# Two graph layers on one core: another order of splits, feature steps, row sums and chunk finishes, and similarity rows written negated in one pass

## The chip, the cores and the metric

The kernel runs on one core of a Trainium2 chip. The engines named below are PE (TensorE, matrix products into PSUM), DVE (VectorE), ACT (ScalarE), POOL (GpSimd) and SP (SyncE, which issues the large loads). The metric is the time of one execution on the device, in microseconds. The kernel before took 990.97, 993.94 and 993.89 us in three runs, a median of 993.89 us.

## The reference

Two layers work on 4096 nodes with 128 features and one dense-stored 4096 x 4096 adjacency matrix. Cut to what is computed:

```python
h = max(layernorm(x), 0)
A1 = alpha * adj;  A1[i, i] += 1 - alpha
x = x + relu(((1 / A1.sum(1))[:, None] * A1 @ h) @ W.T + b)

h = max(layernorm(x), 0)
d = 1 / sqrt(adj.sum(1))
z = leaky_relu((d[:, None] * (adj @ (d[:, None] * h))) @ W1 + b1, 0.1)
d2 = max(sq[:, None] + sq[None, :] - 2 * z @ z.T, 0)      # sq = sum(z * z, -1)
S = exp(-sqrt(d2 + 1e-10) / 2), kept only for the 4 nearest nodes of a row
A2 = S + adj
d = 1 / sqrt(A2.sum(1))
x = x + (d[:, None] * (A2 @ (d[:, None] * h))) @ W2 + b2
```

## The kernel before, in words

The adjacency matrix is read in blocks of 512 x 512 floats (1 MB; chunk r of rows, group s of columns), each laid in one of four slots of a ring in SBUF. SP loads block n into slot n % 4 once the engines that read block n - 4 have counted it off.

**First sweep.** 64 blocks, chunk after chunk. PE multiplies each block with the features of layer one (`plain`, 4 f32 products). DVE adds every block to a running row sum (`row_sums`, line 788). When chunk r - 1 is complete, its end is worked off during stage r, the eight blocks of chunk r: DVE mixes the product (`mix`, line 806), PE multiplies by W and transposes the row sums (`finish1` on PE), DVE turns them into the degrees, the new `x_sb` and its variance (`finish1_a`, `finish1_b`, up to line 843), POOL takes a power (-1/2, line 1041), DVE forms the bias (`finish1_c`, line 848), ACT writes the features of layer two (`features`, lines 579 to 586) and DVE their low part (`finish1_d`, line 854).

Stage r therefore already has the features of layer two for groups s < r. Its last r blocks (here "shared", the first 8 - r are "alone") are multiplied with both sets of features. For that the block is split: ACT rounds it (`upper`, line 594, into `a_hi`), DVE subtracts (`lower`, line 794, into `a_lo`), and PE multiplies the two parts (`in_parts`, lines 359, 361, 368). The parts have two buffers, so `upper` of a shared block waits until PE has done the shared block two before it. `keep_part` (ACT, line 605) copies a partial product out of PSUM, `round_fa` (line 599) and `lower_fa` (line 860) split the features of layer one in the same way.

**Second sweep.** 36 blocks (64 to 99) that were not multiplied with the second features yet, each in parts. Chunk by chunk DVE takes the product (`product2`, lines 897 and 900), PE multiplies by W1 (`weigh2`), DVE makes z (`leaky`), PE transposes it (`turn_z`), ACT and DVE split it (`upper_z`, `lower_z`), PE sums the squares (`sum_squares`), ACT and DVE split the norms (`upper_norm`, `lower_norm`). `squares` on ACT (line 625) gives sq per node.

**Search.** For each of 32 tiles of 128 nodes PE makes four pairs of 512-column products (`pair`, line 462: z times z minus half the norms); ACT writes them as a row of 4096 squared distances (`row_pair`, line 660: Relu, scale -2, bias sq), then reads each half row and writes it back negated (`negate`, line 668). DVE finds the eight largest and their places (lines 966 and 968). Two rows are in flight: ACT may write row t when DVE has searched row t - 2. Every four tiles DVE writes `dist_in` (line 973), POOL takes the root, ACT the exponential, and the degrees and scaled features `feat_c` follow.

**Third sweep.** PE multiplies the blocks with `feat_c`, POOL gathers the near rows (line 1091), ACT scales them, DVE adds, and the result is stored.

Every engine works off its own list in the order in which the code is written; semaphores are the only ties. So an instruction that waits holds up all that stands behind it on its engine.

Of the kernel before, what the change touches and what calls it, by code (L numbers as in the profile page):

```python
# [50 lines left out]
def graph_layers(nc, x_d, at_d, alpha_d, wt_d, b_d, w1_d, b1_d, w2_d, b2_d, ident_d, out_d, u_d):  # L51
# [27 lines left out]
    with ExitStack() as ctx:  # L79
# [147 lines left out]
        row_ready = sem("row_ready")  # L227
# [104 lines left out]
        def _(pe):  # L332
# [793 lines left out]
```

## Time and profile before

| | us |
|---|---|
| runs | 990.97, 993.94, 993.89 |
| the profiled execution | 992.04 |
| its span, first to last instruction | 990.3 |
| PE busy | 907.2 (92%) |
| DVE busy | 716.4 (72%) |
| ACT busy | 502.2 (51%) |
| POOL busy | 214.3 (22%) |

The profile's page gives for each engine the time in which an instruction ran. PE's share is no measure of how near it is to its peak, because products are pipelined and their ends are modelled. The chain that ended last runs through DVE for 32% of the span, PE 26%, DVE's sequencer 14%, POOL 13%, ACT 6%; 8% is issue. As it passes from engine to engine, a single share says little, and the stages have to be read one by one.

### The profile page before, as it was taken

To read this page: it belongs to the slowest core of one execution; us is meant where nothing else is said; L and a number is where in the kernel's file an instruction comes from. 1 tells how busy PE (TensorE), PEld (TensorE's weight loads), DVE (VectorE), ACT (ScalarE), POOL (GpSimd) and SP (SyncE) were. 2 spreads that over 40 slices of the span, in tenths; PEclk is the share of its full clock that TensorE was granted. 3 is DMA by queue.
4 is the path that set the end of the run, shared out by engine and by line. 5 is a ranking of instruction groups with operands and counts; after the bars stand their busy time and mean duration, and the time that the engine had idled before them with its cause. 6 is when DMAs were issued, how large, how long until landed. Compare 5 with 4: busy or idle time off the path is not lost.

```text
span 990.3 us, 9055 instructions
## 1 busy us (share of the span) xinstructions
PE 907.2 (92%) x3266; PEld 600.8 (61%) x3266; DVE 716.4 (72%) x664; ACT 502.2 (51%) x623; POOL 214.3 (22%) x210
## 2 busy tenths in 40 slices
PE   6999998969696969999768899999999999999995
PEld 3555565657575747777556667777777644444443
DVE  6799998878777857999468999999999920111112
ACT  4323133141423345777468888988898703222222
POOL 3000000000101010000000022022022047777773
PEclk9999998989898979999989999999999999999998
DMA  9876665545353557878500023223223379999992
GB/s 335 296 282 260 225 239 208 178 167 200 135 187 117 185 204 285 306 302 316 181 1 0 1 54 75 52 66 75 59 58 74 66 244 352 343 335 356 347 350 70
DMA packets 44397, 187.71 MB, mean 190 GB/s; under 512 B 5568, under 2 KB 14656, under 8 KB 25408
## 3 DMA queue, kind: packets, MB, share of 16 engines
q1 hardware_dynamic: 34240, 174.08, 51.0%
q0 software_dynamic: 4736, 10.49, 3.3%
q10 hardware_dynamic: 5376, 2.56, 0.9%
q8 instruction: 26, 0.43, 0.2%
q14 instruction: 19, 0.16, 0.0%
HBM read 182.91 MB, written 4.19 MB: 189 GB/s over the span
## 4 chain that ended last, share of the span: by engine, by line
DVE 32%; PE 26%; DVEq 14%; POOL 13%; issue 8%; ACT 6%; DMA 1%; ACTq 0%; POOLq 0%
POOL gathered L1091 12%; DVE idx L968 10%; DVEq L967 7%; DVE top L966 7%; PE psum L368 6%; PE psum L359 6%; PE psum L361 6%; DVE acc L788 5%; PE psum L347 4%; DVEq L971 4%; DVE a_lo L794 3%; ACT a_hi L594 3%; PE psum L462 2%; DVEq L781 1%; ACT h L579 1%
## 5 line engine op out<-in xcount | busy, mean ns | idle before, releaser
L794 DVE TENSOR_TENSOR a_lo<-ring,a_hi 128x2048 fp32r<-128x2048 f32 x64 | 146.3, 2288 | 42.2 <-ACT a_hi L594 41.8
L594 ACT ACTIVATE a_hi<-ring 128x2048 fp32r<-128x2048 f32 x64 | 121.8, 1912 | 97.3 <-PE psum L368 90.3
L347 PE MATMUL psum<-ring,feat_c 128*128 128x512 f32 x384 | 167.3, 592 | 0.0
L660 ACT ACTIVATE rows<-psum,sq_col 128x1024 f32<-128x1024 f32 x128 | 138.9, 1108 | 43.0 <-PE psum L462 25.9
L966 DVE MAX8 top<-rows 128x8 f32<-128x4096 f32 x32 | 141.4, 4419 | 11.5 <-ACT rows L668 10.1
L968 DVE FIND_INDEX8 idx<-top,rows 128x8 uint32<-128x4096 f32 x32 | 141.4, 4420 | 0.0
L788 DVE TENSOR_TENSOR acc<-acc,ring 128x2048 f32<-128x2048 f32 x56 | 130.3, 2327 | 5.2
L1091 POOL DMA_INDIRECT gathered<-scaled_features,idx_now x128 | 122.7, 959 | 43.9 <-issue 37.6
L347 PE MATMUL psum<-ring,feat_a 128*128 128x512 f32 x288 | 129.3, 601 | 0.0
L668 ACT ACTIVATE rows<-rows 128x2048 f32<-128x2048 f32 x64 | 122.7, 1917 | 5.4 <-issue 0.4
L347 PEld LDWEIGHTS psum<-ring,feat_c 128*128 128x128 f32 x384 | 72.0, 190 | 86.2 <-issue 85.6
L359 PE MATMUL psum<-a_hi,feat_b_hi 128*128 128x512 f32 x256 | 107.7, 421 | 8.4 <-ACT a_hi L594 6.2
L462 PE MATMUL psum<-z_norm,pick 128*128 128x512 f32 x256 | 94.4, 450 | 16.1 <-ACT rows L660 13.8
L361 PE MATMUL psum<-a_hi,feat_b_lo 128*128 128x512 f32 x256 | 103.5, 404 | 0.0
L347 PEld LDWEIGHTS psum<-ring,feat_a 128*128 128x128 f32 x288 | 54.6, 193 | 61.3 <-issue 60.8
L368 PE MATMUL psum<-a_lo,feat_b_hi 128*128 128x512 f32 x256 | 84.5, 399 | 4.7 <-DVE a_lo L794 4.7
L1041 POOL TENSOR_TENSOR pow_out<-pow_in,neg_half 128x8 f32<-128x8 f32 x8 | 19.0, 2376 | 294.6 <-DVE pow_in L843 294.6
L725 ACT ACTIVATE gathered<-gathered,sim 128x128 f32<-128x128 f32 x128 | 40.4, 390 | 83.0 <-DMA gathered<-scaled_features,idx_now 83.0
L462 PE MATMUL psum<-z_hi 128*128 128x512 f32 x256 | 81.2, 399 | 0.0
L462 PE MATMUL psum<-z_hi,z_lo 128*128 128x512 f32 x256 | 80.8, 397 | 0.0
L462 PE MATMUL psum<-z_lo,z_hi 128*128 128x512 f32 x256 | 80.6, 396 | 0.0
L462 PEld LDWEIGHTS psum<-z_norm,pick 128*128 128x128 f32 x256 | 47.4, 192 | 42.7 <-ACT rows L660 22.0
(109 smaller groups left out, 1020.9 us busy)
## 6 DMA issues: line engine op xcount, KB each, us to landing
ring<-in_at SPq DMA_DIRECT2D x148, 1024.0 KB, 5.0
early_tiles<-in_at SPq DMA_DIRECT2D x32, 512.0 KB, 5.0
x_sb<-in_x SPq DMA_DIRECT2D x8, 256.0 KB, 8.1
scaled_features<-feat_c POOLq DMA_DIRECT2D x8, 256.0 KB, 2.9
gathered<-scaled_features,idx_now POOLq DMA_INDIRECT x128, 5.4
out<-out_sb ACTq DMA_DIRECT2D x8, 256.0 KB, 6.4
b_row<-in_b ACTq DMA_DIRECT2D x3, 64.0 KB, 9.3
w<-in_w ACTq DMA_DIRECT2D x2, 64.0 KB, 9.8
```

What stands on the lines that cost most here:

```text
L347: last = nc.tensor.matmul(psum[:, bank, :], feat[:, s * K + k, :], slot(n)[:, k, :], start=(first and k == 0), stop=(final and k == K - 1))
L359: nc.tensor.matmul(psum[:, bank, :], hi(s, k), a_parts2[0][:, m % 2, k, :], start=(first and k == 0), stop=False)
L361: nc.tensor.matmul(psum[:, bank, :], lo(s, k), a_parts2[0][:, m % 2, k, :], start=False, stop=False)
L368: last = nc.tensor.matmul(psum[:, bank, :], hi(s, k), a_parts2[1][:, m % 2, k, :], start=False, stop=(final and k == K - 1))
L462: last = nc.tensor.matmul(psum[:, BANK_PAIRS + 2 * (at % 2) + b, :], lhs, cols(rhs, 2 * q + b), start=(m == 0), stop=(m == len(parts) - 1))
L594: nc.scalar.activation(a_parts2[0][:, m % 2], slot(n), ACT.Copy).then_inc(hi_ready, 1)
L660: nc.scalar.activation(rows[:, t % 2, q * 2 * CHUNK:(q + 1) * 2 * CHUNK], psum[:, BANK_PAIRS + 2 * (at % 2):BANK_PAIRS + 2 * (at % 2) + 2, ...
L788: nc.vector.tensor_tensor(a, a, r, ALU.add).then_inc(dve_blocks, 1)
L794: return nc.vector.tensor_tensor(a_parts2[1][:, m % 2], slot(n), a_parts2[0][:, m % 2].bitcast(F32), ALU.subtract)
L966: nc.vector.max(top8[:, k, :], rows[:, t % 2, :])
L968: nc.vector.max_index(idx8[:, k, :], top8[:, k, :], rows[:, t % 2, :]).then_inc(row_free, 1)
L1091: nc.gpsimd.indirect_dma_start(out=gathered[at][:, m, :], out_offset=None, in_=u_d, in_offset=bass.IndirectOffsetOnAxis(ap=idx_now[:, at, ...
```

## The change

The lists of ACT, DVE and PE are written in another order from the first shared blocks to the first tiles of the search; the rows are written negated at once, by Identity with scale 2 and a bias of minus sq (a new small tile `neg_sq`), in place of Relu and `negate`; the clamp at zero moves to DVE, where `dist_in` is now written by two instructions. The core of the diff:

```diff
+UPPER_AHEAD = (0, 0, 0, 0, 1, 2, 2, 3)
 ...
 # PE
-                if n < SECOND_AT:
+                if n <= SECOND_AT:
                     pe.wait_ge(lo_ready, m + 1)
-            finish1(CHUNKS - 1)
             for i, (r, s) in enumerate(SECOND):
 ...
                 in_parts(n, ((k % 2, fb_hi_at, fb_lo_at, s == r, s == CHUNKS - 1),))
+                if i == 0:
+                    finish1(CHUNKS - 1)
 ...
+            turn_z(CHUNKS - 2)
+            weigh2(CHUNKS - 1)
+            sum_squares(CHUNKS - 2)
+            turn_z(CHUNKS - 1)
             pe.wait_ge(z_done, CHUNKS - 1)
             pe.wait_ge(q_done, CHUNKS - 1)
-            turn_z(CHUNKS - 2)
             pair(0, 0)
-            weigh2(CHUNKS - 1)
+            sum_squares(CHUNKS - 1)
             pair(0, 3)
-            sum_squares(CHUNKS - 2)
-            turn_z(CHUNKS - 1)
 ...
             pair(0, 1)
-            pair(1, 0)
-            sum_squares(CHUNKS - 1)
-            pair(1, 3)
-            pair(1, 1)
 ...
+            pair(0, 2)
 # ACT
-            for n, (r, s) in enumerate(FIRST):
-                j = n % GROUPS
-                if twice[n]:
+            for r in range(1, CHUNKS):
+                shared = list(range(r * GROUPS + CHUNKS - r, (r + 1) * GROUPS))
+                ahead = UPPER_AHEAD[r]
+                for n in shared[:min(ahead, 1)]:
                     upper(n)
-                if r >= 2 and j == 0:
+                if r >= 2:
                     keep_part(r - 1)
-                if r >= 1 and j == 1:
-                    round_fa(r - 1)
-                if r >= 1 and j == 2:
-                    features(r - 1)
+                round_fa(r - 1)
+                for n in shared[1:ahead]:
+                    upper(n)
+                features(r - 1)
+                for n in shared[ahead:]:
+                    upper(n)
 ...
+                act.drain()
+                nc.scalar.activation(tiles(neg_sq, c), tiles(sq_col, c), ACT.Copy, scale=-1.0)
 ...
-                if n == SECOND_AT:
+                if n == SECOND_AT + 1:
                     keep_part(CHUNKS - 1)
-                if n == SECOND_AT + 3:
+                if n == SECOND_AT + 6:
                     features(CHUNKS - 1)
 ...
-                                     ACT.Relu, scale=-2.0, bias=sq_col[:, t:t + 1]).then_inc(pair_free, 1)
+                                     ACT.Identity, scale=2.0, bias=neg_sq[:, t:t + 1]).then_inc(pair_free, 1)
-            def negate(t, half_row):
 ...
 # DVE, stage r of the first sweep: alone and shared blocks of the stage
+                mix(r - 1)
+                row_sums(alone[0])
+                if r >= 6:
+                    lower(shared[0]).then_inc(lo_ready, 1)
+                    rest = alone[1:]
                 else:
+                    row_sums(alone[1])
+                    rest = alone[2:]
+                finish1_a(r - 1)
+                finish1_b(r - 1)
+                finish1_stats(r - 1)
+                if r == 5:
+                    lower(shared[0]).then_inc(lo_ready, 1)
+                steps = [(row_sums, n) for n in rest]
+                if r <= 4:
+                    steps.append((lower, shared[0]))
+                for n in shared:
+                    if n + 1 in shared:
+                        steps.append((lower, n + 1))
+                    steps.append((row_sums, n))
+                if r == CHUNKS - 1:
+                    steps.insert(-1, (lower, SECOND_AT))
+                for at, (step, n) in enumerate(steps):
 ...
+                    if at == 0:
                         finish1_c(r - 1)
                         lower_fa(r - 1)
+                    if at == 3:
                         finish1_d(r - 1)
 # DVE, second sweep and search
 ...
-                    wait_apart(dve, row_ready, t + 1)
+                    wait_apart(dve, pair_free, (t + 1) * PAIRS + 2)
-                nc.vector.tensor_scalar(dist_in[:, :, :], top8[:, :, 0:NEAR], -1.0, SIM_EPS, ALU.mult, ALU.add).then_inc(dist_wanted, 1)
+                nc.vector.tensor_scalar(dist_in[:, :, :], top8[:, :, 0:NEAR], -1.0, 0.0, ALU.mult, ALU.max)
+                dve.drain()
+                nc.vector.tensor_scalar(dist_in[:, :, :], dist_in[:, :, :], SIM_EPS, None, ALU.add).then_inc(dist_wanted, 1)
```

`finish1_b` is cut in two: its variance part is now `finish1_stats`. In the second sweep DVE's `finish1` steps for the last chunk stand behind the `lower` of blocks 65 (a), 67 (b), 68 (stats), 69 (c) and 70 (d); before it was 65 (a), 66 (b), 67 (c) and 69 (d). The `lower` of block 64 moves into the end of stage 7.

How the lists change is shown at three places. First ACT, stage 5 of the first sweep, before (`h_t` is `keep_part`, `fa_now` is `round_fa`, `h` to `feat_b_hi` is `features`, `a_hi` is `upper`; the last row is the stage's five shared blocks):

```order
L605 ACTIVATE h_t<-psum 128x512
L599 ACTIVATE fa_now<-feat_a 128x512
L579 ACTIVATE h<-x_sb,nbias,pow_out 128x128 x4
L580 ACTIVATE d_col<-pow_out 128x4
L584 ACTIVATE feat_now<-h,pow_out 128x128 x4
L586 ACTIVATE feat_b_hi<-feat_now 128x512
L594 ACTIVATE a_hi<-ring 128x2048 x5
```

The same stage now (the first row holds three blocks of stage 4 and the first of stage 5, the last row three of stage 5 and the first of stage 6):

```order
L590 ACTIVATE a_hi<-ring 128x2048 x4
L601 ACTIVATE h_t<-psum 128x512
L595 ACTIVATE fa_now<-feat_a 128x512
L590 ACTIVATE a_hi<-ring 128x2048
L575 ACTIVATE h<-x_sb,nbias,pow_out 128x128 x4
L576 ACTIVATE d_col<-pow_out 128x4
L580 ACTIVATE feat_now<-h,pow_out 128x128 x4
L582 ACTIVATE feat_b_hi<-feat_now 128x512
L590 ACTIVATE a_hi<-ring 128x2048 x4
```

Two of the stage's five splits stand ahead of the feature step instead of none. Second DVE in the same stage, from the variance on, before (`acc` is `row_sums`, `a_lo` is `lower`, `nbias` is `finish1_c`, `fa_lo_b` is `lower_fa`, `feat_b_lo` is `finish1_d`):

```order
L843 TENSOR_SCALAR pow_in<-mean_var 128x4
L788 TENSOR_TENSOR acc<-acc,ring 128x2048
L848 SCALAR_TENSOR_TENSOR nbias<-mean_var,pow_out 128x4
L860 TENSOR_TENSOR fa_lo_b<-feat_a,fa_now 128x512
L794 TENSOR_TENSOR a_lo<-ring,a_hi 128x2048
L788 TENSOR_TENSOR acc<-acc,ring 128x2048
L794 TENSOR_TENSOR a_lo<-ring,a_hi 128x2048
L788 TENSOR_TENSOR acc<-acc,ring 128x2048
L854 TENSOR_TENSOR feat_b_lo<-feat_now,feat_b_hi 128x512
```

and now:

```order
L830 TENSOR_SCALAR pow_in<-mean_var 128x4
L778 TENSOR_TENSOR a_lo<-ring,a_hi 128x2048
L772 TENSOR_TENSOR acc<-acc,ring 128x2048
L835 SCALAR_TENSOR_TENSOR nbias<-mean_var,pow_out 128x4
L847 TENSOR_TENSOR fa_lo_b<-feat_a,fa_now 128x512
L778 TENSOR_TENSOR a_lo<-ring,a_hi 128x2048
L772 TENSOR_TENSOR acc<-acc,ring 128x2048
L778 TENSOR_TENSOR a_lo<-ring,a_hi 128x2048
L841 TENSOR_TENSOR feat_b_lo<-feat_now,feat_b_hi 128x512
```

One `lower` stands between the variance and the bias, and each `lower` stands one block ahead of its row sum. Third ACT after the last block of the second sweep, before (`feat_now,sq_col` is `squares`, `z_hi` with `z_sq_t` is `upper_z`, `z_norm` is `upper_norm`, `rows<-psum` is `row_pair`, `rows<-rows` is `negate`):

```order
L639 ACTIVATE z_norm<-psum 128x512
L660 ACTIVATE rows<-psum,sq_col 128x1024
L625 ACTIVATE feat_now,sq_col<-norm 128x128 x4
L633 ACTIVATE z_hi<-psum 128x512
L634 ACTIVATE z_sq_t<-psum 128x512
L660 ACTIVATE rows<-psum,sq_col 128x1024
L625 ACTIVATE feat_now,sq_col<-norm 128x128 x4
L639 ACTIVATE z_norm<-psum 128x512
L633 ACTIVATE z_hi<-psum 128x512
L634 ACTIVATE z_sq_t<-psum 128x512
L660 ACTIVATE rows<-psum,sq_col 128x1024
L668 ACTIVATE rows<-rows 128x2048
```

and now:

```order
L640 ACTIVATE z_norm<-psum 128x512
L624 ACTIVATE feat_now,sq_col<-norm 128x128 x4
L628 ACTIVATE neg_sq<-sq_col 128x4
L634 ACTIVATE z_hi<-psum 128x512
L635 ACTIVATE z_sq_t<-psum 128x512
L640 ACTIVATE z_norm<-psum 128x512
L634 ACTIVATE z_hi<-psum 128x512
L635 ACTIVATE z_sq_t<-psum 128x512
L661 ACTIVATE rows<-psum,neg_sq 128x1024
L640 ACTIVATE z_norm<-psum 128x512
L661 ACTIVATE rows<-psum,neg_sq 128x1024 x2
L624 ACTIVATE feat_now,sq_col<-norm 128x128 x4
```

The splits of the last two chunks come first and the rows behind them; the 64 passes over half rows are gone from the list.

## Rows read from the trace of the kernel before

**Rows 1.** Windows by stage; columns: stretch, its length, busy per engine (instructions), clock, DMA.

```profile
43.39:143.34 99.95, 98.81 (x325) 58.29 (x324) 93.88 (x109) 24.46 (x40) 6.74 (x6) 1.00 0.69 256
143.34:187.63 44.29, 39.82 (x141) 27.34 (x140) 36.05 (x38) 12.21 (x16) 2.25 (x2) 0.92 0.59 208
187.63:235.69 48.06, 40.51 (x157) 29.34 (x156) 37.83 (x40) 14.12 (x17) 2.25 (x2) 0.93 0.50 175
235.69:286.54 50.85, 43.23 (x173) 32.50 (x172) 40.08 (x41) 15.93 (x18) 4.21 (x2) 0.93 0.46 165
286.54:340.80 54.26, 45.72 (x188) 35.44 (x186) 42.27 (x42) 19.66 (x20) 4.22 (x2) 0.94 0.44 155
340.80:383.14 42.34, 29.81 (x120) 23.16 (x120) 29.91 (x35) 23.08 (x21) 3.61 (x1) 0.88 0.60 217
383.14:476.07 92.93, 91.59 (x416) 72.32 (x416) 82.45 (x79) 63.85 (x91) 0.00 (x0) 0.98 0.81 302
476.07:524.13 48.06, 35.24 (x133) 26.72 (x134) 23.49 (x18) 30.01 (x41) 1.27 (x1) 0.86 0.18 56
524.13:798.65 274.52, 268.16 (x1037) 193.53 (x1036) 269.67 (x120) 234.56 (x181) 49.65 (x35) 1.00 0.26 60
798.65:990.30 191.65, 180.32 (x486) 85.32 (x484) 30.03 (x60) 44.61 (x137) 130.10 (x140) 0.98 0.84 298
```

**Rows 2.** Timeline of DVE in stage 5; columns: start, length, instruction, idle before it and releaser.

```profile
198.34 0.17 DVE L843 TENSOR_SCALAR pow_in<-mean_var 128x4 f32<-128x4 f32 x1
...
206.66 2.29 DVE L794 TENSOR_TENSOR a_lo<-ring,a_hi 128x2048 fp32r<-128x2048 f32 x1 [5.05 <-ACT a_hi L594]
```

**Rows 3.** Timeline of ACT in stage 5, the feature step and the splits behind it.

```profile
201.04 1.65 ACT L579 ACTIVATE h<-x_sb,nbias,pow_out 128x128 f32<-128x128 f32 x4 [11.45 <-DVE nbias L848]
...
204.73 3.70 ACT L594 ACTIVATE a_hi<-ring 128x2048 fp32r<-128x2048 f32 x2
```

**Rows 4.** Timeline of PE: the first product after a wait, at four places.

```profile
206.77 0.77 PE L359 MATMUL psum<-a_hi,fa_hi 128*128 128x512 f32 x1 [7.55 <-ACT a_hi L594]
...
249.08 0.50 PE L368 MATMUL psum<-a_lo,fa_hi 128*128 128x512 f32 x1 [1.56 <-DVE a_lo L794]
...
383.14 0.50 PE L359 MATMUL psum<-a_hi,feat_b_hi 128*128 128x512 f32 x1 [2.18 <-DVE prod_t L897]
...
383.71 0.62 PE L359 MATMUL psum<-a_hi,feat_b_hi 128*128 128x512 f32 x1
```

**Rows 5.** Groups by line and form; columns: instruction, count, busy, mean ns, idle before.

```profile
L794 DVE TENSOR_TENSOR a_lo<-ring,a_hi 128x2048 fp32r<-128x2048 f32 x64 | 146.3, 2288 | 42.2 <-ACT a_hi L594 41.8
L788 DVE TENSOR_TENSOR acc<-acc,ring 128x2048 f32<-128x2048 f32 x56 | 130.3, 2327 | 5.2
L660 ACT ACTIVATE rows<-psum,sq_col 128x1024 f32<-128x1024 f32 x128 | 138.9, 1108 | 43.0 <-PE psum L462 25.9 <-DVE idx L968 16.7
L668 ACT ACTIVATE rows<-rows 128x2048 f32<-128x2048 f32 x64 | 122.7, 1917 | 5.4 <-issue 0.4
L973 DVE TENSOR_SCALAR dist_in<-top 128x16 f32<-128x16 f32 x8 | 1.3, 168 | 0.0
```

**Rows 6.** Timeline of POOL: the power of chunk 4 and of chunk 5.

```profile
198.59 1.64 POOL L1041 TENSOR_TENSOR pow_out<-pow_in,neg_half 128x8 f32<-128x8 f32 x1 [40.24 <-DVE pow_in L843]
...
246.92 3.60 POOL L1041 TENSOR_TENSOR pow_out<-pow_in,neg_half 128x8 f32<-128x8 f32 x1 [44.63 <-DVE pow_in L843]
```

**Rows 7.** Chain that ended last, in order of time: two shared blocks of stage 4.

```profile
174.90 1.81 PE psum L368 x8
...
180.34 1.81 PE psum L368 x8
```

**Rows 8.** Timeline of ACT in the second sweep: a split behind `upper_z`.

```profile
400.78 1.92 ACT L594 ACTIVATE a_hi<-ring 128x2048 fp32r<-128x2048 f32 x1 [0.30 <-PE psum L368]
```

**Rows 9.** Timeline of DVE: the search of tile 0 and of tile 2.

```profile
503.84 4.43 DVE L966 MAX8 top<-rows 128x8 f32<-128x4096 f32 x1 [7.71 <-ACT rows L668]
...
524.13 4.43 DVE L966 MAX8 top<-rows 128x8 f32<-128x4096 f32 x1 [2.39 <-ACT rows L668]
```

More of the change, by code:

```diff
@@ L110, in graph_layers @@
         sq_col = sb("sq_col", [P, TILES])
+        neg_sq = sb("neg_sq", [P, TILES])
         sim = sb("sim", [P, TILES, NEAR])
@@ L284, in q_bank @@
             return BANK_Q if k < CHUNKS - 2 else k % 2
-        first_pairs = [(0, 0), (0, 3), (0, 1), (1, 0), (1, 3), (1, 1), (0, 2), (1, 2)]
-        pairs = first_pairs + [(t, q) for t in range(2, TILES) for q in range(PAIRS)]
+        pairs = [(0, 0), (0, 3), (0, 1), (0, 2)] + [(t, q) for t in range(1, TILES) for q in range(PAIRS)]
         pair_no = {tq: n for n, tq in enumerate(pairs)}
-        pairs_done = [max(pair_no[t, q] for q in range(PAIRS)) + 1 for t in range(TILES)]
         block = ctx.enter_context(nc.Block())
@@ L696, in similarities @@
                 nc.scalar.activation(tiles(sim, i), dist[:, :, :], ACT.Exp, scale=-0.5).then_inc(sim_ready, 1)
-            for t in range(2, TILES):
+            for t in range(1, TILES):
                 i, k = divmod(t, K)
-                act.wait_ge(row_free, t - 1)
-                for half_row in range(2):
-                    row_pair(t, 2 * half_row)
-                    row_pair(t, 2 * half_row + 1)
-                    last = negate(t, half_row)
-                last.then_inc(row_ready, 1)
+                if t >= 2:
+                    act.wait_ge(row_free, t - 1)
+                for q in range(PAIRS):
+                    row_pair(t, q)
                 if k == 1 and i >= 1:
@@ L861, in lower_fa @@
                                         ALU.subtract).then_inc(fa_lo_ready, 1)
-            for n, (r, s) in enumerate(FIRST):
-                j = n % GROUPS
-                if r > 0 and j == 0:
-                    mix(r - 1)
-                if twice[n]:
-                    lower(n).then_inc(lo_ready, 1)
-                row_sums(n)
-                if r == 0:
-                    if j < GROUPS - SLOTS:
-                        variances(j + SLOTS)
-                    if j <= GROUPS - SLOTS:
-                        biases(j + SLOTS - 1)
-                    if j == GROUPS - 1:
-                        dve.wait_ge(small_in["b"], DMA)
-                        dve.wait_ge(ht_ready, GROUPS)
-                else:
-                    if j == 1:
-                        finish1_a(r - 1)
-                        finish1_b(r - 1)
-                    if j == 2:
+            for j in range(GROUPS):
+                row_sums(j)
+                if j < GROUPS - SLOTS:
+                    variances(j + SLOTS)
+                if j <= GROUPS - SLOTS:
+                    biases(j + SLOTS - 1)
@@ new lines, in _ @@
+            fold_sums()
+            dve.wait_ge(small_in["b"], DMA)
+            dve.wait_ge(ht_ready, GROUPS)
+            for r in range(1, CHUNKS):
+                alone = list(range(r * GROUPS, r * GROUPS + CHUNKS - r))
+                shared = list(range(r * GROUPS + CHUNKS - r, (r + 1) * GROUPS))
+                mix(r - 1)
[3 more added lines that the diff above has]
+                    rest = alone[1:]
+                else:
+                    row_sums(alone[1])
[15 more added lines that the diff above has]
+                for at, (step, n) in enumerate(steps):
+                    if step is lower:
+                        lower(n).then_inc(lo_ready, 1)
+                    else:
+                        row_sums(n)
+                    if at == 0:
@@ L929, in lower_norm @@
                                                op0=ALU.mult, op1=ALU.subtract).then_inc(q_done, 1)
+            dve.drain()
+            dve.sem_inc(dve_blocks, 1)
             dve.wait_ge(small_in["b1"], DMA)
             mix(CHUNKS - 1)
-            for n in range(SECOND_AT, THIRD_AT):
+            for n in range(SECOND_AT + 1, THIRD_AT):
                 lower(n).then_inc(dve_blocks, 1)
@@ L953, in _ @@
             product2(CHUNKS - 1)
+            leaky(CHUNKS - 1)
             lower_z(CHUNKS - 2)
-            leaky(CHUNKS - 1)
             lower_norm(CHUNKS - 2)
```

39 lines of the change are left out of this document (13 added, 26 removed).

## The prediction

> **What bounds the kernel now.** I read the page's busy shares first. No engine is full over the whole span, so I cut the span into windows at the instructions that open a stage: each `mix` of the first sweep, the first block that waits for `product2`, the end of the second sweep, the search of tile 2 and the last `dist_in` [rows 1]. The reader is to compare DVE's busy time with the length of each stretch. In stages 1 to 3 together DVE is busy 93.88 of 99.95 us, and the missing 6.07 us are the short gaps behind its drains, about 2.0 us a stage: DVE sets the pace. In stages 4 to 7 it is busy 36.05, 37.83, 40.08 and 42.27 us of 44.29, 48.06, 50.85 and 54.26. With 2.0 us of gaps each, 6.2, 8.2, 8.7 and 10.0 us are waits. The head of the second sweep has 29.91 busy of 42.34. In the rest of that sweep PE is busy 91.59 of 92.93. Between the end of that sweep and tile 2 of the search no engine is full. In the search DVE is busy 269.67 of 274.52 and PE 268.16. In the tail PE is busy 180.32 of 191.65.
>
> Next I read the timelines to see what ends the waits, in stage 5 as the pattern. The variance is written 10.7 us after the stage's start [rows 2]. POOL takes the power, DVE does a row sum and then the bias. ACT has been waiting for that bias for 11.45 us; only then does it do the feature step (201.04 to 204.73, 3.7 us), and only then the stage's first split of a block [rows 3]. DVE waits 5.05 us for it [rows 2] and PE 7.55 us, after which its first product takes 0.77 us [rows 4], the lower of the two clock levels, against 0.50 us behind waits of 1.56 and 2.18 us. The splits need nothing from the feature step. They only stand behind it.
>
> **Stages 4 to 7.** Nothing is removed here; the order changes. Walk stage 5 in the new order, from its `mix`: variance at 10.7; a `lower` (2.3 each with its gap [rows 5]) to 13.0, whose split ACT made while it used to wait; a row sum to 15.3; bias and `lower_fa` to 16.1. ACT's feature step runs from 15.4 to 19.1, the third split to 21.0. Meanwhile DVE does a `lower` (18.4) and a row sum (20.7) and waits 0.3 us. From there each `lower` is a block ahead of its row sum and PE (5.44 us per shared block [rows 7]) is fed in time. Stages 4 and 6 go alike, with waits of 0.4 and 0.3 us.
>
> Stage 7 has a new wait. POOL's power takes 1.64 us where a drain and a row sum followed the variance, and 3.60 where a `lower` followed at once [rows 6]. In stage 7 the bias now stands one `lower` (2.3 us) behind the variance, so it waits 3.6 - 2.3 = 1.3 us. (In stage 5 a row sum lies between as well, and it waits for nothing.) Behind the waiting bias stand all later row sums, and the ring's loads wait for those; the loads have slots in hand, DVE has not.
>
> The Trainium skill, page "SBUF — State Buffer", section "Who interferes with whom", says that a VectorE instruction with two inputs in SBUF and a GpSimd instruction that reads SBUF exclude each other, and that the one issued first holds the ports. By that rule this order is worse than its counts look, since it puts a two-input `lower` right behind the variance at the two places where little else stands before the bias; the trace agrees with 1.64 against 3.60 us. Were there no such block, the sum would be 2.6 us lower (1.3 here, 1.3 in the head below).
>
> New lengths are then DVE's busy time plus 2.0 us of gaps plus waits: 38.5, 40.2, 42.4, and for stage 7 44.3 + 1.3 + 2.3 (the `lower` of block 64 is done in it) = 47.9. Sum 169.0 against 197.5: **28.5 us less**. Bounds: were every wait to come back on another engine, 0; with no waits at all, 30.8.
>
> **Head of the second sweep.** DVE's work is 29.91 - 2.3 (block 64) = 27.6, with gaps in the same proportion 29.1. Waits that I find by the same walk: 1.3 for the power (a `lower` follows the variance here too); 1.3 for `finish1_d`, since the feature step now stands behind the split of block 70 and takes 3.7; 1.2 for the split of block 71, which stands behind it; 0.5 for the split of block 73. Together 33.4 against 42.34: **8.9 us less**. PE waits here about 2.4 us for `mix` of the last chunk and 2.4 us for block 71, which are of the size that left its level alone or lowered it for a short while [rows 4].
>
> **Rest of the second sweep.** PE sets it, and its list is the same. ACT gets one small copy (`neg_sq`) and a drain per chunk, some 0.3 us, in front of a split; one such split starts after 0.30 us of idle [rows 8], which is the cover. I take 0.5 us for what does not fit; bounds 0 and 7 x 0.3 = 2.1.
>
> **From the sweep's end to tile 2.** Before, the rows of tiles 0 and 1 were mixed with the last splits, and each half row was read again (1.92 us [rows 5]). Count from the sweep's end (476.07), with lengths that the same instructions have in this stretch: `product2` to 1.2, W1 on PE to 2.3, `leaky` to 4.3, `lower_z` to 5.0, transposes to 5.7, first pair 7.8, its row 8.9, norms of the last chunk ready 10.4, second row 11.7, third 13.5, `squares` with the copy 15.0, fourth 16.1. Tile 0 can be searched at 16.2, or at 17.7 if PE, idle for some 3 us before the first pair, runs pairs at the lower level as it did in this stretch (clock 0.86 [rows 1]). Before it was 503.84 - 476.07 = 27.8 [rows 9]. Two searches of 8.95 later comes tile 2, whose row needs two passes (2.2), two pairs at the lower level (6.8) and a last pass (1.1) behind the end of tile 0: 10.1 of 8.95, a wait of up to 1.2 where it was 2.39 us [rows 9]. Tile 2 starts at 34.1 to 36.8; I take 35.2 against 48.06: **12.9 us less**, bounds 11.3 and 14.
>
> **Search.** The 64 negations go, 122.7 us of ACT [rows 5], but ACT did not set the pace: DVE did. What DVE gains is one more small instruction and a drain per four tiles, 8 x 0.25 = **2.0 us more** (0.168 for the like of it [rows 5] and a gap). Identity in place of Relu has no row; it reads and writes the same tile as the 1.108 us pass [rows 5], and even at twice that ACT's four passes (8.9 us) stay under a tile's 9.15. So bounds 0 and 0. The tail begins with the last `dist_in` and moves with it.
>
> **Sum.** 28.5 + 8.9 + 12.9 - 0.5 - 2.0 = 47.8 us. The walk passes work from engine to engine without loss; for some thirty hand-overs I take 2 us back: 45.8. The profiled execution took 992.04, so 946.2; it lies 1.85 below the median of the runs, near their middle otherwise, so I say **947 us**.
>
> **Rivals.**
> - *The waits come back on PE's clock.* A wait of 2.18 us at 383.14 was followed by products of 0.62 us [rows 4], a sign of the lower level. If the new short waits do that once in each of stages 4 to 7, in the head and twice before tile 2, at about 3 us each, 7 x 3 = 21 us return: 947 + 21 - 3 (part of it under DVE's work) = 965. For: that row. Against: the wait of 1.56 us, with 0.50.
> - *The walk is too careful:* no waits in the head and in the stages, no loss in hand-overs, tile 2 at 34.1: 2.3 + 4.3 + 2 + 1.1 = 9.7 less, 937.
> - *Slower: PE stays at its lower level through stages 4 to 7.* Before, a long stop was followed by long unbroken runs of products. Now PE may stop briefly at each shared block, since `lower` of the next block precedes a row sum. A shared block then costs some 5.4 us more [rows 7], and 22 of them 119 on PE's 169 busy us [rows 1], 288 in place of 197: 91 more, less about 19 elsewhere, 1064. PE has some 12 us to spare, so it decides from (12 + 47.8) / 5.4 = 11 blocks at that level. Against: clock 0.92 to 0.94 in these stages though PE stops for 5 to 8 us in each [rows 1, 4].
> - *No change:* the tail is paced by something that does not move with the search, so what is gained waits there. Against: DMA is busy 0.26 in the search [rows 1], so blocks and gathers have room ahead of the tail. It would give 992.
>
> **How the numbers follow.** Forecast 0.72; clock 0.14; too careful 0.08; slower 0.03; no change 0.03. The range is 937 to 965 us: it holds the first three but for their edges. A measurement of this kernel can tell about 0.3% (3 us) from no change. Faster 0.94, same 0.03, slower 0.03.
>
> **What would show it.** Right: stages 4 to 7 of 38 to 49 us, with DVE's waits for `a_hi` (41.8 us in all [rows 5]) below 15 and the clock of these stages at 0.97 or more; block 73 of the second sweep 32 to 35 us behind `mix` of the last chunk; tile 2 searched 34 to 37 us behind the sweep's end; 276 to 277 us from there to the last `dist_in`; the tail within 2 us of 191.65. Wrong: a wait for `a_hi` over 4 us left in a stage, power of 3.6 us with DVE idle behind it in stages 4 to 6, or a row of the search that DVE waits for after tile 2.

## The result, and the profile after

The changed kernel takes 942.49 us (median of 4 runs, 942.00 to 942.91), the kernel before 992.67 (median of 4 runs beside it, 990.97 to 993.94): a ratio of 0.9495, 95% interval 0.9476 to 0.9514. The forecast was 947 us in a range of 937 to 965. The profiled execution took 942.59 us with a span of 940.8, so the working is held against 992.04 - 942.59 = 49.5 us less.

The page's busy times of the kernel after:

```profile
PE 892.4 (95%) x3266; PEld 591.7 (63%) x3266; DVE 716.8 (76%) x672; ACT 387.9 (41%) x567; POOL 219.5 (23%) x210
```

DVE is busy as long as it was (716.4), ACT 114 us less, and the kernel is 50 us faster: ACT's 122.7 us of negations did not pay for that, as the stretches show. Windows cut at the same instructions as in [rows 1], with the same columns:

```profile
143.13:181.24 38.11, 37.39 (x142) 25.48 (x141) 35.80 (x39) 12.23 (x16) 2.25 (x2) 1.00 0.60 220
181.24:220.91 39.67, 39.67 (x160) 28.69 (x159) 37.67 (x41) 14.14 (x17) 6.21 (x2) 1.00 0.58 213
220.91:263.44 42.53, 41.62 (x174) 31.31 (x173) 40.10 (x42) 17.75 (x19) 4.24 (x2) 1.00 0.53 197
263.44:311.43 47.99, 45.04 (x198) 35.72 (x196) 44.52 (x43) 19.90 (x20) 4.22 (x2) 1.00 0.51 179
311.43:345.25 33.82, 25.16 (x109) 18.81 (x109) 27.44 (x34) 21.17 (x20) 3.60 (x1) 1.00 0.78 297
345.25:438.23 92.98, 91.60 (x418) 72.53 (x419) 82.42 (x79) 65.04 (x98) 0.00 (x0) 0.98 0.80 302
438.23:472.30 34.07, 30.81 (x134) 23.43 (x132) 23.32 (x18) 19.17 (x36) 1.27 (x1) 1.00 0.27 77
472.30:748.87 276.57, 268.72 (x1037) 195.43 (x1037) 271.09 (x129) 129.59 (x123) 49.64 (x35) 0.99 0.26 60
748.87:940.80 191.93, 179.69 (x485) 85.20 (x483) 29.92 (x59) 44.72 (x137) 131.30 (x140) 0.97 0.84 297
```

| stretch | before | forecast | after | change |
|---|---|---|---|---|
| stages 4 to 7 | 197.46 | 169.0 | 168.30 | -29.2 |
| head of the second sweep | 42.34 | 33.4 | 33.82 | -8.5 |
| rest of it | 92.93 | 93.4 | 92.98 | 0.0 |
| its end to tile 2 | 48.06 | 35.2 | 34.07 | -14.0 |
| search from tile 2 | 274.52 | 276.5 | 276.57 | +2.0 |
| tail | 191.65 | unchanged | 191.93 | +0.3 |

DVE's busy time in stages 4 to 7 is the same within 2.3 us (block 64's `lower` is done in stage 7 now); the stretches closed around it. A second profiled execution of the same kernel has the other stretches alike, but the head at 34.96 us and the rest of the sweep at 91.42. Together they are 126.4 us there and 126.8 here, so this sum is steadier than either of its parts.

### The profile page after: what moved, and what is told of

It is laid out like the page before. It is cut to its first block, busy times and chain, and to the rows that moved or that the text cites. A ratio compares the mean times of both kernels' runs of the same rounds, so it can differ in the third digit from the quotient of the medians.

```text
span 940.8 us, 8959 instructions
## 1 busy us (share of the span) xinstructions
PE 892.4 (95%) x3266; PEld 591.7 (63%) x3266; DVE 716.8 (76%) x672; ACT 387.9 (41%) x567; POOL 219.5 (23%) x210
## 4 chain that ended last, share of the span: by engine, by line
DVE 32%; DVEq 22%; POOL 15%; PE 12%; issue 12%; ACT 5%; DMA 1%; ACTq 0%; POOLq 0%
POOL gathered L1104 13%; DVEq L978 12%; DVE acc L772 8%; DVE top L977 7%; DVE idx L979 7%; PE psum L346 4%; DVEq L982 4%; DVE a_lo L778 4%; DVEq L765 3%; ACT a_hi L590 3%; PE psum L367 2%; PE psum L358 2%; PE psum L360 2%; PE psum L384 1%; POOL pow_out L1054 1%
## 5 line engine op out<-in xcount | busy, mean ns | idle before, releaser
L661 ACT ACTIVATE rows<-psum,neg_sq 128x1024 f32<-128x1024 f32 x128 | 142.2, 1117 | 146.5 <-PE psum L462 79.4
L778 DVE TENSOR_TENSOR a_lo<-ring,a_hi 128x2048 fp32r<-128x2048 f32 x64 | 146.0, 2286 | 11.6 <-ACT a_hi L590 11.3
L358 PE MATMUL psum<-a_hi,feat_b_hi 128*128 128x512 f32 x256 | 104.4, 408 | 4.5 <-ACT a_hi L590 2.3
L360 PE MATMUL psum<-a_hi,feat_b_lo 128*128 128x512 f32 x256 | 100.8, 394 | 0.0
L367 PEld LDWEIGHTS psum<-a_lo,feat_b_hi 128*128 128x128 f32 x256 | 47.5, 189 | 18.8 <-DVE a_lo L778 9.3
```

Of the source, the lines that this page charges most:

```text
L358: nc.tensor.matmul(psum[:, bank, :], hi(s, k), a_parts2[0][:, m % 2, k, :], start=(first and k == 0), stop=False)
L360: nc.tensor.matmul(psum[:, bank, :], lo(s, k), a_parts2[0][:, m % 2, k, :], start=False, stop=False)
L367: last = nc.tensor.matmul(psum[:, bank, :], hi(s, k), a_parts2[1][:, m % 2, k, :], start=False, stop=(final and k == K - 1))
L661: nc.scalar.activation(rows[:, t % 2, q * 2 * CHUNK:(q + 1) * 2 * CHUNK], psum[:, BANK_PAIRS + 2 * (at % 2):BANK_PAIRS + 2 * (at % 2) + 2, ...
L778: return nc.vector.tensor_tensor(a_parts2[1][:, m % 2], slot(n), a_parts2[0][:, m % 2].bitcast(F32), ALU.subtract)
```

## Where the waits went

Stage 5 in the timeline of DVE, from the variance to the first split that DVE waits for (columns: start, length, instruction, idle before it and what ended it). The last line answers the 5.05 us of [rows 2]:

```profile
191.58 0.17 DVE L830 TENSOR_SCALAR pow_in<-mean_var 128x4 f32<-128x4 f32 x1
191.66 2.28 DVE L778 TENSOR_TENSOR a_lo<-ring,a_hi 128x2048 fp32r<-128x2048 f32 x1
194.03 2.29 DVE L772 TENSOR_TENSOR acc<-acc,ring 128x2048 f32<-128x2048 f32 x1
196.24 0.15 DVE L835 SCALAR_TENSOR_TENSOR nbias<-mean_var,pow_out 128x4 f32<-128x4 f32 x1
...
202.07 2.29 DVE L778 TENSOR_TENSOR a_lo<-ring,a_hi 128x2048 fp32r<-128x2048 f32 x1 [0.25 <-ACT a_hi L590]
```

The same stretch on ACT, against [rows 3]:

```profile
190.41 1.91 ACT L590 ACTIVATE a_hi<-ring 128x2048 fp32r<-128x2048 f32 x1 [3.18 <-DMA ring<-in_at]
196.43 1.65 ACT L575 ACTIVATE h<-x_sb,nbias,pow_out 128x128 f32<-128x128 f32 x4 [4.11 <-DVE nbias L835]
...
200.14 1.90 ACT L590 ACTIVATE a_hi<-ring 128x2048 fp32r<-128x2048 f32 x1
```

ACT still waits for the bias, for 4.11 us in place of 11.45, but the split of the stage's second shared block now stands ahead of that wait. DVE has a `lower` to do when the variance is out, and 0.25 us are left to wait (0.3 was forecast). Over the kernel DVE waits 11.3 us for `a_hi` in place of 41.8, and PE, whose list of waits held 31.4 us for it before, 4.3 us; the second of these two columns counts the waits, the third is the longest one:

```profile
DVE a_lo L778 <- ACT a_hi L590: 11.3, 14, 4.4
PE psum L358 <- ACT a_hi L590: 4.3, 3, 2.3
```

In stages 4 to 7 three of DVE's are left, of 0.25, 0.31 and 0.25 us, 0.8 us where the same stages held 23.8 us before; the 4.4 us stand near the start of the rest of the second sweep, which PE paces.

A second kind of wait is gone as well. Before, each of these stages ended with DVE waiting at the next `mix` for PE's last products: behind its last `lower` DVE had one row sum and the end of the summing left, and PE, at 5.44 us a shared block [rows 7], took longer. This is the end of stage 5 in the kernel before:

```profile
235.69 0.75 DVE L806 SCALAR_TENSOR_TENSOR prod_t<-psum,alpha,h_t 128x512 f32<-128x512 f32 x1 [2.22 <-PE psum L368]
```

The four waits of this kind were 2.17, 2.22, 2.28 and 2.36 us, 9.0 together. In the kernel after, where each `lower` stands a block ahead of its row sum, two row sums are left behind the last one, and none of these four `mix` waits for PE.

The other waits that the forecast named are those of the power and of the head. DVE's timeline, stage 7's bias first and then the head:

```profile
277.44 0.16 DVE L835 SCALAR_TENSOR_TENSOR nbias<-mean_var,pow_out 128x4 f32<-128x4 f32 x1 [1.53 <-POOL pow_out L1054]
...
330.95 0.16 DVE L835 SCALAR_TENSOR_TENSOR nbias<-mean_var,pow_out 128x4 f32<-128x4 f32 x1 [1.53 <-POOL pow_out L1054]
...
334.97 0.69 DVE L841 TENSOR_TENSOR feat_b_lo<-feat_now,feat_b_hi 128x512 fp32r<-128x512 f32 x1 [1.66 <-ACT feat_b_hi L582]
336.77 4.50 DVE L778 TENSOR_TENSOR a_lo<-ring,a_hi 128x2048 fp32r<-128x2048 f32 x2 [1.11 <-ACT a_hi L590]
342.30 2.29 DVE L778 TENSOR_TENSOR a_lo<-ring,a_hi 128x2048 fp32r<-128x2048 f32 x1 [1.03 <-ACT a_hi L590]
```

All four places of the head were forecast, at 1.3, 1.3, 1.2 and 0.5 us; they measure 1.53, 1.66, 1.11 and 1.03.

Behind the second sweep, the searches of tiles 0 and 2 (against [rows 9]):

```profile
454.49 4.43 DVE L977 MAX8 top<-rows 128x8 f32<-128x4096 f32 x1 [6.25 <-ACT rows L661]
...
472.30 4.41 DVE L977 MAX8 top<-rows 128x8 f32<-128x4096 f32 x1
```

Tile 0 comes 16.3 us behind the sweep's end, where it came 27.8 us behind it. Tile 2 follows without a wait, at a granted clock of 1.00 (of PE's two levels, 1.2 and 2.4 GHz, the upper one), where the forecast had PE's pairs at its lower level and a wait of up to 1.2 us.

## Experiments

**The two sweeps undone.** The kernel before, with only the new order behind the second sweep and the rows written negated at once:

```diff
-first_pairs = [(0, 0), (0, 3), (0, 1), (1, 0), (1, 3), (1, 1), (0, 2), (1, 2)]
+pairs = [(0, 0), (0, 3), (0, 1), (0, 2)] + [(t, q) for t in range(1, TILES) ...]
-    ACT.Relu, scale=-2.0, bias=sq_col[:, t:t + 1])    # and negate()
+    ACT.Identity, scale=2.0, bias=neg_sq[:, t:t + 1])
```

> Both sweeps in the order of the kernel before; only the order behind the second sweep and the rows in one pass are new. Theory (the gain is the sum of independent stages): stages 4 to 7 at 44.3, 48.1, 50.9, 54.3 us and the head at 42.3 as before, tile 2 of the search 34 us behind the sweep's end in place of 48, the search 2 us longer: 992.7 - 14 + 2 = 981 us. Rival (the tail is paced elsewhere and a part of the sweep's gain is only moved): under 975 or over 987.

Measured: 979.31 us, ratio 0.9884 (0.9865 to 0.9903). Tile 2 comes at 510.56, 34.07 behind the sweep's end at 476.49, exactly as in the kernel after, and stages 4 to 7 have their old lengths (43.6, 49.3, 51.6, 54.6). By the ratios the order of the two sweeps is worth 0.0389 of 992, 39 us; the windows give 29.2 + 8.5 = 37.7. The parts add, and 0.9884 of 992.67 is the 981 us that were expected.

**The rows read twice again.** The kernel after with `negate` and one `dist_in`:

```diff
-    ACT.Identity, scale=2.0, bias=neg_sq[:, t:t + 1])
+    ACT.Relu, scale=-2.0, bias=sq_col[:, t:t + 1])
...
+    last = negate(t, half_row)
-    tensor_scalar(dist_in, top8, -1.0, 0.0, ALU.mult, ALU.max); drain; tensor_scalar(..., SIM_EPS, ALU.add)
+    tensor_scalar(dist_in, top8, -1.0, SIM_EPS, ALU.mult, ALU.add)
```

> The changed kernel with Relu, negate and one dist_in instruction as before; every order stays new. Theory (the pass over the rows was off the path in the search and cost only at its start): tile 0 starts 3.9 us later (two passes of 1.92 ahead of it), tile 2 does not wait, search 2 us shorter: 942.5 + 3.9 - 2.0 = 944.4 us. Rival (the single pass is what shortens the stretch before tile 2): about 950 to 954, tile 2 waiting for its row.

Measured: 946.22 us, ratio 0.9551 (0.9528 to 0.9574). The sweep ends at 438.50, and DVE's timeline shows tile 0:

```profile
460.06 4.43 DVE L988 MAX8 top<-rows 128x8 f32<-128x4096 f32 x1 [10.08 <-ACT rows L668]
```

That is 21.6 us behind the sweep's end where it was 16.3: 5.3 us lost, 3.9 expected. Tile 2 starts 39.4 us behind the sweep's end and does not wait, as expected. The granted clock of this stretch is 0.96 where it was 1.00; what makes up the further 1.4 us no run separates. The search from tile 2 takes 274.93 in place of 276.57, 1.6 us back. So the 114 us by which ACT is less busy are worth 5.3 - 1.6 = 3.7 us (5.6 by the ratios): they count only where the first row is waited for.

**The order behind the sweep undone.** The kernel after with the old order of pairs, splits and rows between the sweep's end and tile 2, still with one pass:

```diff
-pairs = [(0, 0), (0, 3), (0, 1), (0, 2)] + [(t, q) for t in range(1, TILES) ...]
+first_pairs = [(0, 0), (0, 3), (0, 1), (1, 0), (1, 3), (1, 1), (0, 2), (1, 2)]
 # PE and ACT: turn_z, weigh2, squares and row_pair in the order of before
```

> The changed kernel with the order of PE, ACT and DVE behind the second sweep as before (rows of tile 0 and 1 mixed with the last splits); rows stay in one pass. Theory (the order of pairs gives most of the 14 us): tile 0 some 26 us behind the sweep's end in place of 16, tile 2 at about 44 in place of 34: 952 us. Rival (the single pass gives most): 944 to 946.

Measured: 952.17 us, ratio 0.9617 (0.9599 to 0.9635). DVE's timeline, tile 0, with the sweep's end at 438.16:

```profile
464.62 4.43 DVE L986 MAX8 top<-rows 128x8 f32<-128x4096 f32 x1 [5.81 <-ACT rows L667]
```

Tile 0 is 26.5 us behind the sweep's end, tile 2 44.3. Of the 14.0 us that this stretch gained, 44.3 - 34.1 = 10.2 are the order and 48.1 - 44.3 = 3.8 the single pass under the old order. The granted clock is 0.85 in this stretch and 1.00 in the kernel after, so the 10.2 us hold PE's level too; no run separates it from the order there.

**One split less ahead.** The kernel after with each of stages 4 to 7 splitting one block fewer before the feature step:

```diff
-UPPER_AHEAD = (0, 0, 0, 0, 1, 2, 2, 3)
+UPPER_AHEAD = (0, 0, 0, 0, 0, 1, 1, 2)
```

> The changed kernel with one split fewer ahead of the feature step in each of stages 4 to 7. Theory (DVE sets these stages and its waits add up): one lower in each stage waits for feature step and split, 2.3 us more in stage 4, 4.6 in stages 5 and 6, 2.7 in stage 7, together 14 us: 956.5 us, waits for a_hi up by about as much. Rival (PE's clock costs more than the waits): PE stops for 4 us or more, its granted clock in these stages falls to 0.92 to 0.95 and the time goes above 962. Rival (slack takes the waits up): under 947.

Measured: 966.15 us, ratio 0.9759 (0.9740 to 0.9779), 9.6 us over the expectation and where its first rival had put it (over 962, at a lower clock). Windows of stages 4 to 7:

```profile
142.03:185.65 43.62, 39.15 (x141) 26.85 (x140) 35.97 (x40) 12.20 (x16) 2.25 (x2) 0.92 0.53 194
185.65:230.60 44.95, 40.72 (x157) 29.54 (x156) 37.59 (x41) 14.01 (x17) 4.22 (x2) 0.96 0.52 188
230.60:279.72 49.12, 43.37 (x173) 32.99 (x172) 40.23 (x42) 17.85 (x19) 2.24 (x2) 0.93 0.48 170
279.72:333.90 54.18, 48.55 (x200) 38.15 (x198) 45.08 (x43) 19.77 (x20) 4.21 (x2) 0.94 0.44 159
```

Together 191.9 us against 168.3: 23.6 more, 14 expected. The first waits of DVE are back, 2.24, 5.05, 5.05 and 2.24 us, 14.6 together, near the 14 expected. But ten shorter ones follow them, 8.3 us in all, of which the kernel after has two (0.6 us). The one in stage 4, on DVE:

```profile
171.15 2.29 DVE L778 TENSOR_TENSOR a_lo<-ring,a_hi 128x2048 fp32r<-128x2048 f32 x1 [2.38 <-ACT a_hi L590]
```

and the split that it waits for, on ACT, held by PE, which has not yet done the block two before it:

```profile
169.20 1.92 ACT L590 ACTIVATE a_hi<-ring 128x2048 fp32r<-128x2048 f32 x1 [6.14 <-PE psum L367]
```

PE's timeline, the product behind its wait in stages 4 and 5:

```profile
161.40 0.76 PE L358 MATMUL psum<-a_hi,fa_hi 128*128 128x512 f32 x1 [4.47 <-ACT a_hi L590]
...
206.82 0.77 PE L358 MATMUL psum<-a_hi,fa_hi 128*128 128x512 f32 x1 [4.23 <-ACT a_hi L590]
```

After stops of 4.23 and 4.47 us the product takes 0.77 and 0.76 us, PE's lower level (1.2 GHz), and after 5.75 and 4.89 us in stages 6 and 7 it takes 0.77; the clocks of all four stages fall below 0.97. The expectation counted the first waits alone. The further ones could come from PE's level, since a slower PE frees the split buffers later, or simply from the split being late; the next run tells these apart.

**The same, with PE kept at work.** 16 products of zeros, whose sums nothing reads, stand where PE waits in each of these stages; the rest is as in the run above:

```diff
+    if r >= 4 and j == CHUNKS - r + (0, 0, 0, 0, 0, 1, 1, 2)[r]:
+        for _ in range(16):
+            nc.tensor.matmul(psum[:, BANK_NEAR, :], zeros[:, 0:P], zeros[:, :], start=True, stop=True)
```

> The kernel with one split fewer ahead, with 16 products into an unused PSUM bank put where PE waits for that split in each of stages 4 to 7 (they compute nothing that is used). It lost 23.6 us in these stages where the waits add up to 14. Theory (the rest, about 9 us, is PE at its lower clock level behind waits of 4.2 to 5.8 us, after which PE sets the pace): the fillers keep the level, granted clock of the stages 0.99 or more, 957 us. Rival (the level does not matter, the ring or the split buffers are what is late): clock up, time still 964 to 967.

Measured: 960.70 us, ratio 0.9685 (0.9669 to 0.9702), between the 957 expected and the rival's 964. Stage 4's window:

```profile
142.53:184.08 41.55, 40.73 (x157) 28.35 (x156) 35.97 (x39) 12.22 (x16) 2.25 (x2) 1.00 0.56 202
```

PE's timeline, the product behind the wait there:

```profile
161.91 0.47 PE L358 MATMUL psum<-a_hi,fa_hi 128*128 128x512 f32 x1 [0.82 <-ACT a_hi L593]
```

Stages 4 to 7 take 186.2 us, 5.7 less than without the products. DVE's first waits are the same 14.6 us (2.25, 5.07, 5.05, 2.25); the further ones fall from 8.3 to 3.2. The clocks of the four stages are 1.00, 1.00, 0.96 and 1.00. So of the 23.6 us, 14.6 are the splits that came late again, 5.7 PE's level, which reached DVE through the two split buffers, and some 3 are waits on the same way that the products did not remove. The expectation had given some 9 us to the level, and the first rival of the run above more than to the waits: it had the clock right and its share wrong. In both runs none of the four `mix` waits for PE although the splits are late, so DVE's new order alone is enough to end the 9.0 us of such waits.

**The kernel before, with PE kept at work** in the same way, 20 products in each of stages 4 to 7:

```diff
+    if r >= 4 and j == CHUNKS - r + (0, 0, 0, 0, 0, 0, 1, 2)[r]:
+        for _ in range(20):
+            nc.tensor.matmul(psum[:, BANK_NEAR, :], zeros[:, 0:P], zeros[:, :], start=True, stop=True)
```

> The kernel before with 20 such products in each of stages 4 to 7, where PE waits 4.5 to 7.6 us for the split behind the feature step. Theory (what these stages lost before, 28 to 29 us, is in part waits and in part the lower clock level, some 3 us a stage): 12 us less, 980 us, with DVE's first wait of 5.05 us still there. Rival (it was all waits of the list): no change, 992.

Measured: 983.64 us (979.42 to 986.75), ratio 0.9932 (0.9909 to 0.9954): 6.8 us less by the ratio (4.6 to 9.0), where 12 were expected. The profiled execution is the fastest of the four. Its windows of stages 4 and 5:

```profile
142.99:184.57 41.58, 41.58 (x161) 29.11 (x160) 35.88 (x39) 12.24 (x16) 2.25 (x2) 1.00 0.59 213
184.57:231.25 46.68, 43.70 (x177) 32.10 (x176) 37.64 (x39) 14.14 (x17) 2.25 (x2) 1.00 0.51 187
```

Stages 4 to 7 take 189.6 us in place of 197.5 although DVE's first waits in them are as long as before (2.25, 5.05, 5.06, 5.07 us). The shorter waits behind them, 5.2 us before, are gone, and the waits at `mix` fall from 9.0 to 7.2. So in this execution 7.8 of the 29.2 us that the change gained there are PE's level, which fell behind the long stops. The other 21 us remain with PE at its upper level (1.00, and 0.97 in stage 7): the splits (DVE waits 18.6 us for `a_hi` here and 0.8 in the kernel after) and the waits at `mix` (7.2 and none), less the new 1.5 us for the power and the 2.3 us of block 64's `lower`.

**A drain behind the variance.** The power of stage 7 and of the head takes 3.60 us because a `lower` starts beside it. A drain on DVE lets POOL go first:

```diff
                 finish1_stats(r - 1)
+                dve.drain()
...
                     finish1_stats(CHUNKS - 1)
+                    dve.drain()
```

> The changed kernel with a drain of DVE between the variance and the lower that follows it (stages 5, 7 and the head), so that POOL's power can start first. Theory (whoever starts first holds the other up): the power takes 1.64 in place of 3.60 us in these three places, the bias of stage 7 and of the head waits no more, 1.3 to 1.5 us less each: 939.6 us. Rival (DVE's lower is then held up by the power for as long): lower of 3.9 us, 942 to 943.

Measured: 940.09 us, ratio 0.9483 (0.9462 to 0.9505). By the medians that is 2.4 us under the kernel after, but the intervals overlap, so what the drain does is read from the stages. POOL's timeline, stage 7:

```profile
273.58 1.64 POOL L1056 TENSOR_TENSOR pow_out<-pow_in,neg_half 128x8 f32<-128x8 f32 x1 [36.18 <-DVE pow_in L830]
```

and DVE's there:

```profile
273.60 2.34 DVE L778 TENSOR_TENSOR a_lo<-ring,a_hi 128x2048 fp32r<-128x2048 f32 x1
275.86 0.15 DVE L835 SCALAR_TENSOR_TENSOR nbias<-mean_var,pow_out 128x4 f32<-128x4 f32 x1
```

The same place without the drain, in the kernel after, on POOL:

```profile
273.81 3.61 POOL L1054 TENSOR_TENSOR pow_out<-pow_in,neg_half 128x8 f32<-128x8 f32 x1 [36.19 <-DVE pow_in L830]
```

and on DVE:

```profile
273.63 2.28 DVE L778 TENSOR_TENSOR a_lo<-ring,a_hi 128x2048 fp32r<-128x2048 f32 x1
```

The power started 0.02 us ahead of the `lower` takes 1.64 us, and the bias does not wait. Started 0.18 us behind it, 3.61. Stage 7 is 1.4 us shorter (46.63). In the head the bias waits no more either, but its length is 34.21 us in place of 33.82, with a wait of 2.11 us for block 73's split in place of 1.03. The kernel after shows such a wait too, in its second profiled execution (2.18 us, head 34.96). With the rest of the sweep the head takes 125.6 us, against 126.8 and 126.4 in the two executions of the kernel after.

**One `dist_in`.** The clamp at SIM_EPS in one instruction, which takes max(-x, SIM_EPS) for max(-x, 0) + SIM_EPS:

```diff
-    tensor_scalar(dist_in, top8, -1.0, 0.0, ALU.mult, ALU.max)
-    dve.drain()
-    tensor_scalar(dist_in, dist_in, SIM_EPS, None, ALU.add)
+    tensor_scalar(dist_in, top8, -1.0, SIM_EPS, ALU.mult, ALU.max)
```

> The changed kernel with dist_in written by one instruction (times -1, then at least 1e-10) in place of two. Theory (DVE sets the search, and each instruction of its list costs its time and its drain): 8 x 0.25 = 2.0 us less, 940.5 us, the search 274.5 us long. Rival (PE, as full as DVE there, takes over): no change, 942.5.

Measured: 941.01 us, ratio 0.9485 (0.9470 to 0.9501), again with an interval that overlaps the one of the kernel after. The search from tile 2 takes 274.95 us in place of 276.57: the second instruction with its drain cost 1.6 us, 0.2 for each of eight. The profiled execution took 942.23 us all the same, since its head took 35.75 us with the same instructions.

**All of it.** The drain, the one `dist_in`, and `squares` of the last chunk behind the fourth row pair of tile 0 in place of ahead of it:

```diff
             row_pair(0, 1)
-            squares(CHUNKS - 1)
             row_pair(0, 2)
+            squares(CHUNKS - 1)
```

> Both edits above, and the squares of the last chunk behind the fourth row of tile 0 in place of ahead of it. Theory: 2.9 + 2.0, and tile 0 up to 0.9 us earlier since its fourth pair is ready that much before ACT takes it: 942.5 - 5.8 = 936.7 us. Rival (the parts share a wait): 939 or more.

Measured: 936.03 us, ratio 0.9448 (0.9423 to 0.9472). DVE's timeline, tile 0, with the sweep's end at 433.41:

```profile
448.75 4.43 DVE L979 MAX8 top<-rows 128x8 f32<-128x4096 f32 x1 [5.34 <-ACT rows L661]
```

Tile 0 is 15.3 us behind the sweep's end (16.3). With stage 7 1.4, the head and the rest of the sweep together 2.2 and the search 2.0 us shorter that makes 6.5 us of this execution, where 5.8 were expected. Run once more on one chip beside the kernel after, it takes 937.25 us (ratio to the kernel before 0.9455, 0.9441 to 0.9469) against 944.05 (0.9511, 0.9492 to 0.9529): 6.8 us faster than the kernel after by the medians and 5.6 by the ratios, with intervals that do not meet. It beats both kernels. What was expected of these two repeats:

> The changed kernel with the drain, the single dist_in instruction and the squares behind the fourth row, once more. Theory: 5.8 us under the changed kernel, 0.9437 of the time before. Rival (the first timing was the chip's spread): under 3 us.

> The changed kernel once more, for the comparison with the next one on one chip: 0.9495 of the time before, about 942.5 us.

## Why the forecast held, and where it did not

*Stages 4 to 7* (28.5 forecast, 29.2 measured). The main cause was the right one: DVE and PE waited for a split that stood behind a feature step which it did not need. The 6.2 to 10.0 us that the prediction called waits were not all of that kind: 23.8 us in these stages were waits for `a_hi` and 9.0 were waits at `mix` for PE's last product, which the prediction did not name. Its new order removed both. Lengths of 38.5, 40.2, 42.4 and 47.9 against 38.11, 39.67, 42.53 and 47.99 bear the walk out stage by stage. Undoing the order gives the old lengths back. Nor did the prediction separate what went by way of PE's level, 7.8 us in the run that kept PE at work. The sum came out because that level fell behind the same stops; against that run the change of order is worth some 21 us.

*Head* (8.9 forecast, 8.5 measured). The four waits are where the walk put them, and three of them 0.2 to 0.5 us longer. The wait for block 73's split was mis-sized most, 0.5 against 1.03 (2.18 in the second execution). Since the head and the rest of the sweep trade some 1.5 us between executions, the agreement of the head alone to 0.4 us is in part luck; the two together gained 8.5 and 8.9 us, with 8.4 forecast.

*From the sweep's end to tile 2* (12.9 forecast, 14.0 measured). The step that failed is PE's level: the walk let the pairs before tile 2 run at the lower one, because the old stretch had a clock of 0.86. In the new order the clock is 1.00 and tile 2 waits for nothing, so the stretch came out at its lower bound of 34.1. Two pairs of tile 2 took 3.8 us in place of the walk's 6.8, and its row was ready 6.4 us behind the end of tile 0's search in place of 10.1. Tile 0 at 16.3 is the 16.2 of the walk at the higher level.

*Rest of the sweep and search.* The 0.5 us for `neg_sq` in the rest of the sweep were not lost: it is 0.05 us longer than before, and in the second execution 1.5 us shorter. The 2.0 us for `dist_in` were (2.05), and both the run with rows read twice and the one with one `dist_in` give 1.6 of them back.

*The sum.* Two us were taken back for hand-overs between engines. They did not appear: 47.8 forecast without them, 49.5 measured. With 1.1 us before tile 2, they are most of the 4.5 us between 947 and 942.5.

*The power.* 1.3 us were forecast for stage 7 and for the head; 1.53 was measured in both. The Trainium skill, page "SBUF — State Buffer", section "Who interferes with whom", says that the issue order decides which of the two engines blocks. The trace agrees on one side: a power that starts behind a `lower` takes 3.61 us and not 1.64. On the other side the hold is short: a `lower` that starts 0.02 us behind a power takes 2.34 us where it takes 2.28 without one, so it is not held for the power's 1.64. (Lengths on POOL are rough in the profile; the 0.06 us are DVE's.)

*The rivals.* In stages 4 to 7 the waits did not come back on PE's clock: PE's longest waits there are 0.72, 0.79 and 1.58 us, where they were 4.5 to 7.6, and the clock is 1.00. In the second sweep the rival did come true once in each profiled execution of the kernel after, behind a stop of 2.2 or 2.3 us (the last section shows it), but for an estimated 1.1 to 1.6 us, by the lengths of the two executions, and not the 3 it reckoned with. With one split less ahead the stops are 4.2 to 5.8 us, and the lower level cost 5.7 us in stages 4 to 7.

## What to carry to other kernels

On an engine that works off a list, a step that must wait should have the independent work ahead of it, and enough of that to last through the wait: here one split fewer gave back 23.6 of the 29.2 us of these stages. Work that another engine needs should also stand ahead of work that nobody waits for: a `lower` one block ahead of its row sum ended the 9.0 us of waits at `mix`. Price a saved pass by who waits for its end, not by its busy time: 114 us of ACT were worth 3.7. And where a long stop slows the engine that was stopped, the price of a wait is its length and what follows it; a run with filling products separates the two.

## What was not expected of the hardware

Stops of 4.2 to 5.8 us on PE were followed by products of 0.76 us in place of 0.47, and this cost about 1.4 us a stage (5.7 over four) beyond the wait. Stops of 2.2 us had no fixed outcome. At the start of the rest of the second sweep the kernel after has one in both of its profiled executions. On PE in the first, and then in the second:

```profile
345.25 0.53 PE L358 MATMUL psum<-a_hi,feat_b_hi 128*128 128x512 f32 x1 [2.21 <-DVE prod_t L904]
...
346.00 0.63 PE L358 MATMUL psum<-a_hi,feat_b_hi 128*128 128x512 f32 x1
```

```profile
345.60 0.50 PE L358 MATMUL psum<-a_hi,feat_b_hi 128*128 128x512 f32 x1 [2.19 <-DVE prod_t L904]
...
346.17 0.39 PE L358 MATMUL psum<-a_hi,feat_b_hi 128*128 128x512 f32 x1
```

The second execution has its products of 0.63 us earlier, behind a stop of 2.32 us in the head, after which the first stayed at 0.39. That fits the 1.1 to 1.6 us that shift between the head and the rest of the sweep, and a difference of that size in one of the two says nothing about an edit.

Which of POOL's power and DVE's `lower` starts first, by some 0.02 to 0.2 us, changes the power by 2.0 us and the `lower` by 0.06, and a drain on DVE is enough to turn the order. The cast on POOL shows both sides of it. In stage 5 of the kernel after it starts 0.14 us behind a `lower` and takes 2.61 us, in stage 7 it starts 0.03 us ahead of a row sum (278.31) and takes 0.61, as it always did before:

```profile
197.06 2.61 POOL L1060 CAST fa_hi<-fa_now 128x512 fp32r<-128x512 f32 x1 [1.63 <-DVE fa_lo_b L847]
...
278.28 0.61 POOL L1060 CAST fa_hi<-fa_now 128x512 fp32r<-128x512 f32 x1 [0.87 <-DVE fa_lo_b L847]
```

That row sum, on DVE, takes 2.73 us where most take 2.29, so here DVE is held, for 0.44 us:

```profile
278.31 2.73 DVE L772 TENSOR_TENSOR acc<-acc,ring 128x2048 f32<-128x2048 f32 x1
```

ScalarE's Identity with a bias, reading PSUM, takes 1117 ns for 128x1024 by the groups of the kernel after, where Relu took 1108 [rows 5]: the new form costs 0.8% of a pass.

```profile
L661 ACT ACTIVATE rows<-psum,neg_sq 128x1024 f32<-128x1024 f32 x128 | 142.2, 1117 | 146.5 <-PE psum L462 79.4 <-DVE idx L979 67.1
```
